# Turning q and k with float32r matmuls in place of float32 transposes, in a fused transformer layer

### What does this kernel compute?

```python
h = ada_rms(x, time_emb, ln1_w, ln1_tw)
q = (h @ Wq.T).reshape(b, s, NQ, HD).transpose(0, 2, 1, 3)
k = (h @ Wk.T).reshape(b, s, NKV, HD).transpose(0, 2, 1, 3)
v = (h @ Wv.T).reshape(b, s, NKV, HD).transpose(0, 2, 1, 3)
q = apply_rope(q, pos_ids)
k = apply_rope(k, pos_ids)
scores = jnp.einsum('bkgsd,bktd->bkgst', qg, k) / jnp.sqrt(jnp.float32(HD))
attn = jax.nn.softmax(scores, axis=-1)
ctx = jnp.einsum('bkgst,bktd->bkgsd', attn, v)
x = res + ctx @ Wo.T
h = ada_rms(x, time_emb, ln2_w, ln2_tw)
return x + silu(h @ Wg.T) * (h @ Wu.T) @ Wd.T
```

### What was edited?

The operands of the six turns stay as float32r, and each turn is an ordinary float32r matmul with the 128 x 128 block as the stationary operand and a float32r identity as the moving one. ScalarE makes that identity once at the start from the loaded float32 one, before its first qkv copy, and TensorE waits for it once. The transposes of probabilities, context and x2 are untouched.

```diff
--- before.py
+++ after.py
@@ -87,7 +87,7 @@
         mlp_ps = ctx.enter_context(nc.psum_tensor("mlp_ps", [P, 4, 2, TOK], F32))
 
 
-        ident_sb = sb("ident_sb", [P, P])
+        ident_sb, ident_r = sb("ident_sb", [P, P]), sb("ident_r", [P, P], F32R)
         pos_sb, pos_f = sb("pos_sb", [P, B], I32), sb("pos_f", [P, B])
         freq_sb = sb("freq_sb", [P, HALF])
         cond_sb = sb("cond_sb", [P, C, B])
@@ -158,6 +158,7 @@
         x2n_done, x2_turned, h2_hi_done, h2_lo_done = (sem(n) for n in ("x2n_done", "x2_turned", "h2_hi_done", "h2_lo_done"))
 
 
+        ident_ready = sem("ident_ready")
         gu_mm, tanh_done, last_m_lo = sem("gu_mm"), sem("tanh_done"), sem("last_m_lo")
         primed = gate_done, m_done, m_hi_done, m_lo_done, down_mm, y_done = [
             sem(n) for n in ("gate_done", "m_done", "m_hi_done", "m_lo_done", "down_mm", "y_done")]
@@ -508,6 +509,8 @@
             nc.scalar.activation(wqkv_hi[:], wqkv_sb[:], ACT.Copy).then_inc(qkv_w_hi, 1)
             norm1_high(0, 0, 1)
             rope_tables(FIRST_SEQS, 1 + TRIG_STEPS)
+            act.wait_ge(ld_ident, 16)
+            nc.scalar.activation(ident_r[:], ident_sb[:], ACT.Copy).then_inc(ident_ready, 1)
             qkv_out(0, 0)
             square1(1, 1, 1)
             norm1_high(1, 1, 1)
@@ -553,13 +556,12 @@
                 wait(pe, k_lo_done, t + 1)
                 wait(pe, p_lo_done, 2 * t)
                 for i in range(2):
-                    mm = nc.tensor.transpose(bank_a[:, i * S:(i + 1) * S],
-                                             k_hl[:, i].rearrange("p r d -> p (r d)").bitcast(F32), ident_sb[:])
+                    mm = nc.tensor.matmul(bank_a[:, i * S:(i + 1) * S], k_hl[:, i].rearrange("p r d -> p (r d)"), ident_r[:],
+                                          start=True, stop=True)
                 mm.then_inc(k_turned, 1)
                 for i in range(NQ // 2):
-                    mm = nc.tensor.transpose(bank_b[:, i * S:(i + 1) * S],
-                                             q_hl[:, 2 * i:2 * i + 2].rearrange("p h l d -> p (h l d)").bitcast(F32),
-                                             ident_sb[:])
+                    mm = nc.tensor.matmul(bank_b[:, i * S:(i + 1) * S], q_hl[:, 2 * i:2 * i + 2].rearrange("p h l d -> p (h l d)"),
+                                          ident_r[:], start=True, stop=True)
                 mm.then_inc(q_turned, 1)
 
             def scores(t):
@@ -740,6 +742,7 @@
             pe.wait_ge(qkv_w_lo, 1)
             project_qkv(0, 0)
             pe.wait_ge(ld_ident, 16)
+            pe.wait_ge(ident_ready, 1)
             keep_warm(SPARE["before_qk"])
             turn_qk(0)
             keep_warm(SPARE["before_scores"])
```

### Where does the old version spend its time?

One profiled execution on the slowest core, in us unless ns is written; L12 is line 12 of the kernel. 1 busy time (PEld: TensorE's weight loads), 2 busy tenths in 40 slices (PEclk: granted clock), 3 DMA queues, 4 the chain that ended last, 5 costly groups with the idle time before them and its releaser, 6 DMA issues.

```text
span 269.4 us, 6691 instructions
## 1 busy us (share of the span) xinstructions
PE 244.7 (91%) x2097; PEld 236.0 (88%) x2097; DVE 200.8 (75%) x473; ACT 171.9 (64%) x484; POOL 119.8 (44%) x219
## 2 busy tenths in 40 slices
PE   2667587789999999999999999999999999999996
PEld 2656476689999999999999999999999999989995
DVE  3568989967978598868976798679786988495253
ACT  2478677667795677668675767676957775643230
POOL 1161948425653464626471657246534644314050
PEclk9999989999999999999999999999999999999999
DMA  6892432000001000100001000100010001000101
GB/s 199 274 390 96 112 127 78 4 0 2 1 1 41 2 0 1 39 0 0 0 0 39 0 0 0 39 0 0 0 39 0 0 2 40 2 0 0 41 0 41
DMA packets 5200, 10.86 MB, mean 40 GB/s; under 512 B 1088, under 2 KB 1472, under 8 KB 4928
## 3 DMA queue, kind: packets, MB, share of 16 engines
q1 hardware_dynamic: 4464, 10.05, 10.6%
q10 hardware_dynamic: 720, 0.61, 0.7%
HBM read 8.55 MB, written 2.10 MB: 40 GB/s over the span
## 4 chain that ended last, share of the span: by engine, by line
PE 73%; DVE 13%; issue 6%; ACT 3%; DMA 2%; SPq 1%; POOL 1%; DVEq 1%; ACTq 0%
PE mlp_ps L533 15%; PE mlp_ps L535 15%; PE mlp_ps L534 15%; PE half_ps L573 6%; PE half_ps L598 3%; DVE ctx_sum L794 3%; DMA tw_sb<-in_tw_dram 2%; DVE ctx_n L802 2%; PE bank_a L588 2%; PE bank_b L588 2%; PE bank_a L607 2%; PE bank_a L533 2%; PE bank_a L535 1%; PE bank_a L534 1%; PE bank_b L533 1%
## 5 line engine op out<-in xcount | busy, mean ns | idle before, releaser
L533 PE MATMUL mlp_ps<-h_hi,wgu_hi 128*128 (+1 forms) x256 | 74.4, 291 | 0.1
L535 PE MATMUL mlp_ps<-h_hi,wgu_lo 128*128 (+1 forms) x256 | 72.0, 281 | 0.0
L534 PE MATMUL mlp_ps<-h_lo,wgu_hi 128*128 (+1 forms) x256 | 71.9, 281 | 0.0
L285 POOL TENSOR_TENSOR m_lo<-wgu_sb,m_hi 128x512 fp32r<-128x512 f32 x31 | 40.0, 1290 | 48.2 <-ACT m_hi L437 48.2
L392 ACT ACTIVATE probs<-half_ps,shift 128x128 f32<-128x128 f32 x128 | 36.5, 379 | 23.6 <-DVE shift L780 23.6
L533 PEld LDWEIGHTS mlp_ps<-h_hi,wgu_hi 128*128 128x128 f32 x256 | 48.3, 189 | 0.4 <-DVE h_lo L823 0.3
L534 PEld LDWEIGHTS mlp_ps<-h_lo,wgu_hi 128*128 128x128 f32 x256 | 48.4, 189 | 0.0
L535 PEld LDWEIGHTS mlp_ps<-h_hi,wgu_lo 128*128 128x128 f32 x256 | 48.3, 189 | 0.0
L847 DVE SCALAR_TENSOR_TENSOR wgu_sb<-wgu_sb,mlp_ps 128x512 f32<-128x512 f32 x32 | 22.0, 688 | 31.4 <-ACT wgu_sb L432 31.4
L533 PE MATMUL mlp_ps<-wd_hi,m_hi 128*128 128x256 f32 x128 | 38.0, 297 | 0.0
L535 PE MATMUL mlp_ps<-wd_hi,m_lo 128*128 128x256 f32 x128 | 35.9, 280 | 0.0
(11 more groups left out here) (107 smaller groups left out, 613.9 us busy)
## 6 DMA issues: line engine op xcount, KB each, us to landing
xT_sb<-in_xT_dram SPq DMA_DIRECT2D x8, 256.0 KB, 3.0
x_sb<-in_x_dram SPq DMA_DIRECT2D x8, 256.0 KB, 3.5
wgu_sb<-in_wgu_dram SPq DMA_DIRECT2D x1, 2048.0 KB, 10.2
out_dram<-x_sb SPq DMA_DIRECT2D x7, 256.0 KB, 2.0
wd_sb<-in_wd_dram SPq DMA_DIRECT2D x1, 1024.0 KB, 12.3
tw_sb<-in_tw_dram SPq DMA_DIRECT2D x2, 256.0 KB, 4.8
wqkv_sb<-in_wqkv_dram ACTq DMA_DIRECT2D x1, 320.0 KB, 6.6
wo_sb<-in_wo_dram ACTq DMA_DIRECT2D x1, 256.0 KB, 7.1
```

Source lines behind the costliest of these rows:

```text
L285: nc.gpsimd.tensor_tensor(m_lo[:, 2 * q:2 * q + 2], act_m[:, q % 2], m_hi[:, 2 * q:2 * q + 2].bitcast(F32), ALU.subtract).then_inc(m_lo_do ...
L533: nc.tensor.matmul(out_ap, a_hi, b_hi, start=first, stop=False)
L534: nc.tensor.matmul(out_ap, a_hi, b_lo, start=False, stop=False)
L535: return nc.tensor.matmul(out_ap, a_lo, b_hi, start=False, stop=last)
```

### How fast was the old version?

| what | value |
|---|---|
| time, median of 3 runs | 272.4 us (272.3 to 272.75) |
| span of the profiled execution | 269.4 us |
| TensorE busy, 0 to 18 us | 9.25 us |
| TensorE busy, 18 to 50 us | 23.53 us |
| TensorE busy, 50 to 240 us | 185.51 us of 190 |
| TensorE busy, 240 to 269.4 us | 26.38 us |
| weight load before a float32r product / before a transpose of q | 189 / 141 ns |
| float32 products of line 737 (128 x 128 by 16 columns), weight load, median | 333 ns |
| one transpose of q, start to end | 273 ns |
| ScalarE idle before the first qkv copy (13.07 us) | 2.52 us |

### What happened to the run time?

New time over old: 1.0072, so slower.

| | before | after |
|---|---|---|
| time, median of 20 runs each | 272.44 us (271.18 to 273.86) | 274.34 us (272.46 to 275.78) |
| ratio, 95% interval | | 1.0072 [1.0053, 1.0092] |
| span of the profiled execution | 269.4 us | 271.7 us |
| TensorE busy | 244.7 us | 247.8 us |
| mean granted clock of the profiled execution | 0.994 | 0.975 |

A forecast was written before the change was run, and what follows sets the result against it. TensorE, busy for 185.5 of 190 us from 50 to 240 us, was taken to bound the kernel. 96 turn matmuls at 0.01 us more each add 0.9 us, giving 273.2 us, with a range of 271.8 to 282 us.

The forecast's parts named there:

- the step that gave the size: Loaded stage: each turn matmul costs 0.12 us in place of 0.11, 96 x 0.01 = 0.9 us more.
- a branch that did not come: Turns: float32r with 128 columns streams like several passes, 9 us more, 281 to 282 us; chance one in four.
- A block costs 0.12 in place of 0.11 us, 0.9 us more in all: Six turn matmuls per sequence, 96 in all: halved streaming hidden behind weight loads, each 0.01 us longer.
- The 0.115 us that the prediction worked out from the half-speed weight load: Bound of a float32r matmul by its load: 0.21 us near the start, divided by 1.8.
- its two other branches: Over 84 turn matmuls: several passes, 9 us more, chance one in four; or loads fully hidden, 3.8 us less.
- The weight load forbids the gain: Turns: 128 columns should take 0.06 to 0.07 us, but the float32r load bounds a matmul at about 0.115 us.
- several passes for 128 columns: Turns: float32r loses its single pass, 0.11 x 84 = 9 us more, 281 to 282 us; chance one in four.
- fully hidden loads: Turns: each matmul falls to 0.065 us, 0.045 x 84 = 3.8 us less, 268.6 us; chance of faster 0.17.
- The copy of the identity is free: Start, ScalarE: the one new copy falls into the 2.5 us in which it waits for the first projection.

The follow-up runs named there:

- the first experiments: Four edits run together: early transposes back (ratio 0.9986), early float32r only (1.0081), identity copy alone (0.9982), changed kernel with more spare matmuls (0.9978).

### Why was the prediction right on the side and wrong on the reason?

The prediction was 273.2 us with a range of 271.8 to 282 us; 274.34 us was measured. The side (slower) and the range held, and that was in part luck: the loss came from a place that was no term of the sum, the step that gave the size did not hold, and the upper half of the range belonged to a branch that did not come.

- **The main cause of the measured outcome: TensorE's clock falls more often in the first 65 us.** In the profiled runs the granted clock between 18 and 65 us is 0.85 after and 0.96 before, about 14 us at 1.2 GHz in place of 4, and 2.58 us are lost by 65 us. With the float32 transposes put back in the turns of sequences 0 to 4 alone the kernel took 272.86 us, ratio 0.9986; with float32r in those five turns alone it took 274.56 us, ratio 1.0081. The prediction took only the loaded stage into its sum and gave the first 50 us no term, although TensorE is busy for only 23.5 of the 32 us from 18 to 50 there, spare matmuls stand in the code, and the clock row of that stretch already read 0.95. This term was missing altogether. The row of the kernel before from 18 to 50 us (TensorE busy us behind the length of 32.00, granted clock the third number from the end):

```profile
18.00:50.00 32.00, 23.53 (x176) 20.23 (x176) 27.48 (x60) 24.74 (x70) 17.63 (x30) 0.95 0.34 113
```

- **It is the streaming, not the kind of the instruction.** The turn takes the same 0.11 us per block either way, but the float32r one streams for only part of it. The direct test kept the float32r turns and their weight loads in the first five sequences and let four of six matmuls stream 256 columns in place of 128: ratio 1.0018 in place of 1.0081, clock 0.004 below the kernel before in place of 0.019. Three more spare matmuls after each of the first four turns brought the changed kernel to 272.08 us, ratio 0.9978. Taking twelve spare matmuls of 256 columns from the kernel before, with all its transposes, slowed it by 0.69%; taking six changed nothing that can be seen (ratio 0.9997, up to 1.0026), and whether the loss is in proportion the intervals don't tell. What exactly the clock follows stays open. That more streaming around the first turns holds it up is shown by the clocks; how much of the time it gives back beside the weight loads is known only within the intervals of two runs that overlap a little.
- **"A block costs 0.12 in place of 0.11 us, 0.9 us more in all": wrong in size.** In the loaded stage the starts lie 0.112 us apart against 0.109 of the transposes, and the whole turn, up to the second product behind it, takes 0.79 us in place of 0.78: about 0.2 us over 16 turns, not 0.9. The 0.115 us that the prediction worked out from the half-speed weight load was close; rounding it to 0.12 made a difference of 0.003 into 0.01. Over eleven turns of the loaded stage the changed kernel even came 0.24 us closer to the kernel before, 0.02 us a turn: every second sequence is 0.05 to 0.06 us shorter, through a shorter wait ahead of the transposes of the context in the one laid side by side, and the others are 0.01 us longer. The prediction also counted 84 turn matmuls from 50 us on, where 13 turns, 78 matmuls, stand; that moves its two other branches by 0.3 to 0.7 us.
- **"The weight load forbids the gain": right.** Float32r matmuls with 64 columns, added to the loaded stage, still started 0.115 us apart and cost 0.106 us each, while 16-bit matmuls of 97 columns with weight loads of 98 ns start 0.04 us apart. The weight load of a float32r block takes 192 ns where that of a transpose took 141, and the matmul's shorter streaming is hidden behind it. The Trainium skill, page "TensorE: Matmul & The Clock Gate", section "LDWEIGHTS (loading the stationary operand)", gives the columns of the load divided by 1.2 in ns, an estimate of 107 ns for 128. At the full clock the distance between starts, 0.112 to 0.115 us, agrees within a tenth; the load's own row, 192 ns, does not, nor does the 0.21 us between the starts of 16-column products near the start of the kernel, where the durations are those of the lower clock. There the measurement decides.
- **The two branches that were priced and did not come:** several passes for 128 columns (281 to 282 us) and fully hidden loads (268.6 us). Starts 0.11 us apart exclude both.
- **The copy of the identity is free: right.** The copy and its wait alone, with all transposes kept, took 272.12 us, ratio 0.9982.

The profiled pair shows the fall of the clock in place, but its two executions are better than the average of their kernels (0.994 and 0.975). The other runs bear the cause out: the 20 timed runs of the changed kernel have a mean granted clock of 0.969; the kernel before, in 31 runs taken beside the first experiments, had 0.987. Among the 20, the four with the highest clock (0.975) average 273.0 us and the three with the lowest (0.963 and less) 275.3 us.

### What carries over to other kernels?

Where TensorE is partly idle, an instruction that does the same work with less streaming can cost more than it saves, as it did here by 1.9 us: look at the granted clock of the stretch that is not bound by TensorE, not only at the stage that is. There, columns that run beside a weight load are nearly free (384 of them took 0.01 us) and can hold the clock up; twelve spare matmuls in existing waits gave back 1.9 us here. And a stream of matmuls that each load a fresh 128 x 128 float32r block took 0.11 us per matmul with 64 columns as with 128, so turning with it instead of a transpose (0.109 us) gained nothing in the loaded stage. Last, count several executions before believing a clock: the kernel before ran with a mean granted clock of anything from 0.968 to 1.00.

### What was not expected of the hardware?

- Float32 transposes hold the clock up better than float32r matmuls that do the same turn: mean granted clock 0.987 in the kernel before, 0.968 with float32r in the first five turns alone. The Trainium skill, page "TensorE: Matmul & The Clock Gate", Part 4, says that transposes don't count as busy in the same way and that the full clock does not engage for them. In this case the transposes follow both levels of the clock: four in a row took 0.60 us at a granted clock of 1.00 and 1.06 us at the lower level (the first turn of the profiled execution with the early transposes back). And transposes in the place of matmuls went with a higher clock, so the measurement decides.
- With float32r turns in which four of six matmuls stream 256 columns, one of 128 columns is followed after 0.06 us (28.32 to 28.38 us) and one of 256 after 0.13 us (three in 28.32 - 27.92), while the four together keep the pace of 0.115 us of the loads.
- The kernel before lost nothing that can be seen when six spare matmuls around its first turns were left out (ratio 0.9997), and 0.69% when twelve were.
